# Far-token routing moved to the first attention pass, expert tiles woven into the third, results sent per tile

## The edit

- Far tokens are normalised and routed during the first pass's softmax, and placed before the second pass. GpSimd then scatters them one transfer at a time, each waited for, with the last three rotation doublings between the first ones.
- Layer 0's tiles begin after the second pass: tiles 0 to 2 before the third pass's queries, 3 to 11 around and between its pairs of heads (whose scores now share one set of PSUM banks), 12 and 13 before its softmax, and the rest behind it, with the near tokens' routing between them.
- Each scattered row carries its place. GpSimd sends every finished tile by an indirect DMA to token order, so the gathers become plain loads; far loads, gates and sums run between the last five tiles.
- First weights come from DRAM per tile into a ring of four, in place of the resident array and VectorE's copy. The tile's transpose and its down product have one PSUM bank each instead of two.
- The recurrence's angles are made before the first pass, for all doublings at once.

Helpers whose bodies are only moved are left out; blank lines too.

```diff
...
+GAP1 = 3
+S_FIRST = 4
+S_LAST = S_FIRST + HEADS // 2
+GAP2 = S_LAST + 2
+ROUTE = 7
+FAR_HEAD = 7
+NEAR_ROUNDS = (T0 - 2 - TFAR) // RING
+NEAR_LAST = TFAR + RING * NEAR_ROUNDS
+NEAR_AT = GAP2 + ROUTE
+FAR_TURNS = [(a, min(a + 3, NT)) for a in range(NA, NT, 3)]
+ROW0 = D + 2
+ROW1 = 2 * ROW0
 REST = D + 2
...
+                def load_w(k, c, e):
+                    t = RING * k + c
+                    if not isinstance(t, int) or t >= RING:
+                        sp.wait_ge(sem("h_ready"), t - (RING - 1) + tiles_before(l))
+                    sp.dma_start(w_now[:, c % RING, :], w_fc[:, bass.ds(e, 1), :].rearrange("c e h -> c (e h)")).then_inc(
+                        sem(f"w_loaded{c % RING}"), 16)
...
+                def next_rest(k, c):
+                    sp.wait_ge(sem(f"ys_sent{c % RING}"), 16 * (k + (c // RING + 1 + earlier(l, c % RING))))
+                    load_rest(k + 1, c)
...
+                def load_back(q):
+                    lo, hi = ARRIVAL[q]
+                    for k, y in enumerate((y0, y1)):
+                        sp.dma_start(y[:, lo:hi, :], back[k * N + lo * P:k * N + hi * P, :].rearrange("(j p) c -> p j c", p=P)
+                                     ).then_inc(sem(f"back_loaded{q}"), 16)
+                def wait_sent(tiles):
+                    for r in range(RING):
+                        sp.wait_ge(sem(f"ys_sent{r}"), 16 * len(range(r, tiles, RING)))
...
                 wait_scattered(("far", "all")[l])
                 for c in range(RING):
                     load_tile(0, c)
-                    if l:
-                        load_rest(0, c)
+                e = ids(0, RING)
+                for c in range(RING):
+                    load_w(0, c, e[c])
+                    load_rest(0, c)
+                e = ids(RING, 2)
                 for c in range(RING):
                     step(0, c)
+                    if c >= 2:
+                        load_w(0, c + 2, e[c - 2])
                 whole = (T - RING) // RING
                 if l == 0:
                     turn = (TFAR - RING) // RING
                     rounds(1, turn)
                     wait_scattered("near")
+                    whole = TFAR // RING + 1
                     rounds(turn, whole)
                 else:
                     rounds(1, whole)
-                for t in range(RING * whole, T + RING * (1 - l)):
+                left = range(RING * whole + 2, T)
+                e = ids(left[0], len(left))
+                for t in range(RING * whole, T):
                     if t + RING < T:
                         step(0, t)
-                    finish(0, t - RING)
+                    if t + 2 < T:
+                        load_w(0, t + 2, e[t + 2 - left[0]])
+                    next_rest(0, t - RING)
+                    if l == 0 and t == TFAR + RING:
+                        wait_sent(TFAR)
+                        for q in range(len(CHUNKS["far"])):
+                            load_back(q)
+                if l == 0:
+                    sp.wait_ge(sem("ys_ready"), T0)
+                    load_experts(sp, 1)
+                    wait_sent(T0)
+                    load_back(len(CHUNKS["far"]))
...
+            def scatter_row(g, l, k, j):
+                pool.indirect_dma_start(ROWS[l], bass.IndirectOffsetOnAxis(ap=posu[:, k, j:j + 1], axis=0),
+                                        token_rows[:, j, 0:WIDTH[l]], None).then_inc(sem("scattered_" + g), 16)
+            def send_tile(l, t):
+                r = t % RING
+                pool.wait_ge(sem("ys_ready"), t + 1 + tiles_before(l))
+                where, rows_ = ((back, 2 * N), (out_rows, N))[l]
+                pool.indirect_dma_start(where, bass.IndirectOffsetOnAxis(ap=target[r], axis=0),
+                                        ys[:, r, :], None, bounds_check=rows_ - 1, oob_is_err=False
+                                        ).then_inc(sem(f"ys_sent{r}"), 16)
...
+            for m in range(NPOW - 3):
+                double(m)
+            ready_to_scatter("far", 0)
+            sent = 0
+            for k in range(2):
+                if k:
+                    set_places(NA, NT, N)
+                    pool.wait_ge(sem("places_set"), 3)
+                for j in range(NA, NT):
+                    scatter_row("far", 0, k, j)
+                    sent += 1
+                    if k == 0 and j - NA < 3:
+                        double(NPOW - 3 + j - NA)
+                    pool.wait_ge(sem("scattered_far"), 16 * sent)
+            for t in range(NEAR_AT):
+                send_tile(0, t)
+            ready_to_scatter("near", 0)
+            for k in range(2):
+                for j in range(NA):
+                    scatter_row("near", 0, k, j)
+                if k == 0:
+                    send_tile(0, NEAR_AT)
+                    pool.wait_ge(sem("scattered_near"), 16 * NA)
+                    set_places(0, NA, N)
+                    pool.wait_ge(sem("places_set"), 4)
+            for t in range(NEAR_AT + 1, T0):
+                send_tile(0, t)
+            pool.wait_ge(sem("scattered_near"), 16 * NA * 2)
+            set_places(0, NT, 0)
+            pool.wait_ge(sem("places_set"), 5)
+            ready_to_scatter("all", 1)
+            for j in range(NT):
+                scatter_row("all", 1, 0, j)
             for t in range(T1):
-                r = t % RING
-                pool.wait_ge(sem("ys_ready"), t + 1 + tiles_before(1))
-                pool.indirect_dma_start(out_rows, bass.IndirectOffsetOnAxis(ap=target[:, r:r + 1], axis=0),
-                                        ys[:, r, :], None, bounds_check=N - 1, oob_is_err=False
-                                        ).then_inc(sem(f"ys_sent{r}"), 16)
+                send_tile(1, t)
...
+            def router_far(h):
+                g = h - FAR_HEAD
+                if 0 <= g < len(FAR_TURNS):
+                    lo, hi = FAR_TURNS[g]
+                    act.wait_ge(sem("turned_far"), g + 1)
+                    act.activation(hTr[:, g % 2, 0:(hi - lo) * P], ps[:, 7, 0:(hi - lo) * P], ACT.Identity, scale=modcol[0][:, CB:CB + 1],
+                                   bias=modcol[0][:, SB:SB + 1]).then_inc(sem("hT_far"), 1)
...
+            def gated(q):
+                lo, hi = ARRIVAL[q]
+                act.wait_ge(sem(f"back_loaded{q}"), 16 * 2)
+                for k, y in enumerate((y0, y1)):
+                    for j in range(lo, hi):
+                        ins = act.activation(y[:, j, :], y[:, j, :], ACT.Copy, scale=gate[:, k, j:j + 1])
+                ins.then_inc(sem("gated"), 1)
+            tile_rounds(0, TFAR, NEAR_ROUNDS)
+            for t in range(NEAR_LAST, T0):
+                tiles(0, t, t + 1)
+                if t - NEAR_LAST < len(CHUNKS["far"]):
+                    gated(t - NEAR_LAST)
...
+                def pair(i, banks):
                     for b in range(2):
-                        pe.wait_ge(sem("max_free"), 2 * i + (HEADS * it + b + 1))
+                        pe.wait_ge(sem("max_free"), 2 * i + (HEADS * it + b + (1 if banks == 2 else 2)))
                         for j in range(nj):
-                            mm = pe.matmul(ps[:, 3 * b + j, 0:nw], qs[:, bass.ds(i, 1), j * P:(j + 1) * P],
+                            mm = pe.matmul(ps[:, 3 * (b % banks) + j, 0:nw], qs[:, bass.ds(i, 1), j * P:(j + 1) * P],
                                            ks[:, bass.ds(2 * i + b, 1), 0:nw], start=True, stop=True)
                         mm.then_inc(sem("s_ready"), 1)
+                if it < 2:
+                    with pe.Fori(0, HEADS // 2) as i:
+                        pair(i, 2)
+                else:
+                    with pe.Fori(0, HEADS // 8) as i:
+                        e = ids(RING * i + (S_FIRST - 2), RING)
+                        for c in range(RING):
+                            pair(RING * i + c, 1)
+                            tile(0, i, S_FIRST + c, e[c])
...
+            scores(0)
             attend(0)
-            router0("far")
+            turn_att(0)
+            count("far")
+            pe.wait_ge(sem("counts_read"), 1)
+            next_queries(0)
+            scores(1)
             attend(1)
-            count("far")
+            pe.wait_ge(sem("experts_placed"), 1)
+            pe.wait_ge(sem(f"ld_experts0"), 32)
+            pe.wait_ge(sem("out_gated"), 3)
+            turn_x(0, 0, 0)
+            turn_x(0, 0, 1)
+            tiles(0, 0, 1)
+            turn_att(1)
+            tiles(0, 1, 2)
+            next_queries(1)
+            tiles(0, 2, GAP1)
+            scores(2)
+            tiles(0, S_LAST, S_LAST + 1)
             attend(2)
-            pe.wait_ge(sem("att_done"), 3)
-            for j in range(NA):
-                mm = pe.transpose(ps[:, 5, j * P:(j + 1) * P], att[2][:, j, :], ident[:])
-            mm.then_inc(sem("attT"), 1)
+            tiles(0, GAP2, GAP2 + 1)
+            turn_att(2)
+            tiles(0, GAP2 + 1, GAP2 + 2)
             pe.wait_ge(sem("attT_copied"), 1)
```

(217 more changed lines are left out.)

702 lines of the change are left out of this document (293 added, 409 removed).

## The computation

```python
h = _layernorm(x, axis=-1) * (1 + ca) + sa
x = x + ga * _L0_attn_ref(h, ...)          # 3 passes, 16 heads of 8, windows 256, 281, 309
h = _layernorm(x, axis=-1) * (1 + cb) + sb
x = x + gb * _L0_ffn_ref(h, ...)           # top 2 of 8 experts, 128 -> 512 -> 128, GELU
...
h = _layernorm(x, axis=-1) * (1 + ca) + sa
x = x + ga * _L1_attn_ref(h, ...)          # recurrence over the tokens
h = _layernorm(x, axis=-1) * (1 + cb) + sb
x = x + gb * _L1_ffn_ref(h, ...)           # top 1 of 8 experts, ReLU
```

## The kernel as it stood

| what | before |
|---|---|
| time, median of 3 (lowest to highest) | 546.58 us (546.35 to 547.11) |
| profiled execution: its own time; span in the profile | 546.86 us; 545.1 us |
| mean granted TensorE clock | 0.775 |
| TensorE matmul busy | 357.4 us (66%) |
| VectorE busy | 330.1 us (61%) |
| ScalarE busy | 181.2 us (33%) |
| GpSimd busy | 193.1 us (35%) |
| chain that ended last | TensorE 47%, VectorE 25%, issue 9%, DMA 7%, GpSimd 5%, ScalarE 3% |

### One profiled run, no edit

One profiled execution on the slowest core, in us unless ns is written; L12 is line 12 of the kernel. 1 busy time (PEld: TensorE's weight loads), 2 busy tenths in 40 slices (PEclk: granted clock), 3 DMA queues, 4 the chain that ended last, 5 costly groups with the idle time before them and its releaser, 6 DMA issues.

```text
span 545.1 us, 8658 instructions
## 1 busy us (share of the span) xinstructions
PE 357.4 (66%) x2164; PEld 253.0 (46%) x2165; DVE 330.1 (61%) x974; ACT 181.2 (33%) x376; POOL 193.1 (35%) x341
## 2 busy tenths in 40 slices
PE   0743689656998166899689999991057160089990
PEld 0532233532433132433579999991037150078880
DVE  7787788768600969600676656664469887037680
ACT  1012046410453010554145445445460550034440
POOL 9010000577889700377030000366600005614541
PEclk9975569855799655899779999996577555579996
DMA  2896000000000000011112222232190001233320
GB/s 65 268 369 262 1 0 0 3 0 0 2 0 0 0 0 0 16 53 53 35 58 78 58 63 67 72 93 62 48 329 19 0 1 54 102 81 75 95 54 0
DMA packets 36217, 34.55 MB, mean 63 GB/s; under 512 B 6259, under 2 KB 26949, under 8 KB 36192
## 3 DMA queue, kind: packets, MB, share of 16 engines
q1 hardware_dynamic: 32432, 26.83, 15.9%
q0 software_dynamic: 3712, 7.44, 4.5%
q10 hardware_dynamic: 48, 0.00, 0.0%
HBM read 19.92 MB, written 14.79 MB: 64 GB/s over the span
## 4 chain that ended last, share of the span: by engine, by line
PE 47%; DVE 25%; issue 9%; DMA 7%; POOL 5%; ACT 3%; DVEq 1%; SPq 0%; ACTq 0%; POOLq 0%
PE ps L886 13%; PE ps L1001 10%; PE ps L1012 8%; DMA wide<-back,posu 5%; DVE mx L1488 4%; PE ps L860 4%; PE ps L827 3%; PE ps L875 3%; POOL rows L460 3%; DMA y<-back,posu 1%; DVE stats L1133 1%; PE ps L991 1%; DVE rs_a L1127 1%; DVE rs_a L1126 1%; DVE wide L1698 1%
## 5 line engine op out<-in xcount | busy, mean ns | idle before, releaser
L460 POOL DMA_INDIRECT rows<-token_rows,posu x48 | 48.3, 1005 | 131.3 <-DVE token_rows L1443 60.0
L1612 DVE TENSOR_TENSOR hb<-ps,b_in 128x512 f32<-128x512 f32 x69 | 47.6, 690 | 66.5 <-PE ps L1001 55.9
L1001 PE MATMUL ps<-xsT,w_now 128*128 128x128 f32 x552 | 78.8, 289 | 6.9 <-DVE w_now L1604 2.9
L1001 PEld LDWEIGHTS ps<-xsT,w_now 128*128 128x128 f32 x552 | 70.4, 200 | 12.4 <-issue 5.1
L1012 PE MATMUL ps<-w_out,hg 128*128 x552 | 74.6, 280 | 1.5 <-ACT hg L679 1.2
L886 PE MATMUL ps<-wide,v_now 128*32 128x309 f32 (+2 forms) x256 | 71.5, 419 | 2.9 <-ACT wmod L604 1.7
L1012 PEld LDWEIGHTS ps<-w_out,hg 128*128 128x128 f32 x552 | 68.5, 196 | 1.8 <-issue 1.7
L679 ACT ACTIVATE hg<-hb 128x512 f32<-128x512 f32 x69 | 43.4, 630 | 49.8 <-DVE hb L1612 49.8
L1488 DVE TENSOR_REDUCE mx<-ps 128x512 f32 (+2 forms) x48 | 43.5, 948 | 12.1 <-PE ps L860 12.1
L860 PE MATMUL ps<-feat,qs 128*128 x128 | 38.3, 435 | 13.9 <-DVE mx L1488 9.5
L827 PE MATMUL ps<-identb,stack 128*128 128x128 bf16 x152 | 17.4, 311 | 41.4 <-DVE stack L1323 16.2
(11 more groups left out here) (335 smaller groups left out, 589.5 us busy)
## 6 DMA issues: line engine op xcount, KB each, us to landing
rows<-zeros SPq DMA_DIRECT2D x22, 256.0 KB, 5.2
xs<-rows SPq DMA_DIRECT2D x69, 64.0 KB, 1.9
back<-ys SPq DMA_DIRECT2D x46, 64.0 KB, 1.6
w_in<-in_L_ffn_w_fc SPq DMA_DIRECT2D x1, 2048.0 KB, 10.9
w_in<-in_L_ffn_W SPq DMA_DIRECT2D x1, 2048.0 KB, 8.5
rest<-rows SPq DMA_DIRECT2D x23, 65.0 KB, 1.8
token_rows<-in_L_attn_x SPq DMA_DIRECT2D x1, 832.0 KB, 6.4
wmod<-in_L_wmod SPq DMA_DIRECT2D x2, 384.0 KB, 3.2
```

Source lines behind the costliest of these rows:

```text
L460: pool.indirect_dma_start(ROWS[l], bass.IndirectOffsetOnAxis(ap=posu[:, k, j:j + 1], axis=0), token_rows[:, j, 0:WIDTH[l]], None).then_inc ...
L1001: mm = pe.matmul(ps[:, c % RING, n * P:(n + 1) * P], w_now[:, c % 2, n * P:(n + 1) * P], xsT[:, c % 2, :], start=True, stop=True)
L1612: v.tensor_tensor(hb[:, c % 2, :].rearrange("p (b t) -> p b t", b=NB), ps[:, c % RING, :].rearrange("p (b t) -> p b t", b=NB), b_in[:, l, ...
```

## A guess before measuring

The prediction took the first layer as a chain of three attention passes, expert tiles on TensorE, then gathers. It summed 546.6 - 38 + 9 + 17 + 2 + 17 + 3 = 556.6 us, say 557, 80% range 531 to 577.

## Timing with the edit

New time over old: 1.1475, so slower.

| what | before | after |
|---|---|---|
| time, median (lowest to highest) | 546.47 us (545.20 to 548.29) | 627.56 us (623.64 to 631.00) |
| after / before | | 1.1475, 95% interval 1.1443 to 1.1508 |
| profiled execution: its own time; span | 546.86 us; 545.1 us | 630.42 us; 628.7 us |
| mean granted TensorE clock | 0.775 | 0.779 |

The kernel became about 15% slower, 81 us. The prediction had 557 us with a range of 531 to 577.

A forecast was written before the change was run, and what follows sets the result against it.

The forecast's parts named there:

- The stage behind the third softmax: Third softmax to last results: 32 tiles about 66 us, plus 20, 8 and 4 us, make 98 us, gaining 38 us.
- Routing the far tokens early: First pass: routing and placing far tokens puts about 9 us of small VectorE and ScalarE work on the chain.
- The far scatter and the first tiles: Around pass two: scatter ends near 200 us, so tile 0 waits 17 us; tile operations in the gap add 2 us.
- Tiles between the pairs of scores: Third pass's scores: a pair takes near 4.6 us instead of 2.4, so eight pairs cost 17 us more.
- Layer 1: Second layer: its first weights arrive after its scatter instead of lying in SBUF, costing 3 us.
- Streaming the first weights: Weights from DRAM per tile: priced only in the second layer, where first weights arrive after the scatter, 3 us.
- The forecast's case for a faster kernel: Far scatter keeps ahead of pass two, pairs take 4 us: 17 and 6 us off, 533 us; chance of faster 0.37.

## Afterwards

### Why the prediction was wrong

The main cause of the slowdown: work was moved from one place in each engine's order to another, and in its new place it was still on the chain. The third softmax ended 67 us later (325.78 instead of 258.64 us), the stage behind it, which lost 14 of its 46 tiles and its gathers, kept its length (139.4 us instead of 136.4), and layer 1 lost 13 us more. Three parts were isolated, 39 us together: far gates and sums between the last tiles (20 us off when moved behind them), rotation doublings inside the far scatter (17 us off when done ahead of it) and fewer PSUM banks for layer 1 (6 us off when given back). Undone together they took 627.6 us to 588.6 us. The rest was read from the traces by stage, and was not undone.

- **The stage behind the third softmax, forecast at 98 us, took 139.4 us.** This step failed, and its 41 us are more than half of the miss of 71 us. The forecast added up 32 tiles at 2.05 us, 20 us for all near routing and far gating between them, and 12 us for the last transfers and far normalisation: it treated the other work as a small addition to tiles at full rate. At 2.05 us a tile, an estimate from the tiles in each window (about 12.5, 13 and 7.5) gives about 19 us that were not tiles from 327 to 372 us, 7 us from there to 406 and 32 us from there to 453, and with the 12 us of the last transfers 70 us, where 32 had been forecast. In the first window near LayerNorm, choice and placement made TensorE wait 11.2 us for a bias on VectorE (trace alone). In the second, 13 tiles alone took 34 us, with 7 us of waits for streamed weights. In the last, weights queued behind loads of results cost 5.3 us, and with far gates and sums between them three of the last tiles came 7.6 to 7.8 us apart. VectorE was busy there for only 16.75 of 47 us: its sums waited 2.8 us each time for ScalarE's gates, the next tile's bias came behind the sums, and the next gates behind that tile's nonlinearity. TensorE waited 3.8 to 4.3 us in each turn, the granted clock was 0.67 over the window, and the eight up matmuls of a tile took 1.91 us instead of 1.06. With gates and sums moved behind the last tile, the clock was 0.86 from 406 to 431 us and the kernel was 20 us faster. The last send and load took 12 us from issue to gates where 8 had been forecast.
- **Routing the far tokens early, forecast at 9 us, came with 20.8 us up to the second pass** (10.0 to the end of pass one and 10.8 in the gap behind it). The routing itself was sized about right, by trace alone: 5.2 us inside pass one and, with the doublings out of the gap, 4.6 us in the gap. The sum put two other things at nothing. GpSimd's doublings slowed VectorE's query work in the gap, a cast of 128 x 384 from 0.36 to 1.8 us and the whole from 11.1 to 17.3 us; with the doublings done ahead of the scatter, the gap was 19.6 us instead of 25.8. And pass one's first score came 4.8 us later, of which 3.4 us are the recurrence's angles, made on VectorE ahead of the first queries (trace alone).
- **The far scatter and the first tiles, forecast at 19 us, cost 20.7 us.** Transfers waited for one at a time, with the doublings between them, ended at about 209 us, and tile 0 waited 15.6 us for its rows, where 17 had been forecast. This step was right in its mechanism (each transfer 2.55 us after the one before, forecast 2.6), though both the scatter's end and the moment tile 0 was asked for came some 9 us later than forecast; with the doublings done ahead of the scatter that wait was 0.6 us.
- **Tiles between the pairs of scores, forecast at 17 us, cost 25.6 us with the queries.** The mechanism was right: a pair with a tile took 4.28 us (forecast 4.6) instead of 2.39, 15 us in eight pairs. The sum left out three more tiles of this stage, one behind the first query turn and two around the second, about 2 us each, and the first pairs, where the up matmuls still took about 2 us. No engine was full there (in 57 us TensorE was busy 39 us and VectorE 32), but with one set of banks the two went by turns. With the eight tiles taken out and two sets of banks, the third softmax ended 20.6 us earlier, and the same eight tiles behind it took 18.3 us: the kernel took 626.6 us, the same within its spread. So the place between the pairs gave nothing and took next to nothing.
- **Layer 1, forecast at 3 us, cost 13.5 us.** Only the weights' later arrival was in the sum. The fewer banks were not: the helper for tiles is shared, so layer 1 also went down to them. From the issue of its last scatter to the end it took 83 us instead of 71. With the banks of before, the kernel was 6 us faster; TensorE's waits for VectorE fell from 4.7 to 0.3 us and those for streamed weights rose from 1.7 to 4.7. The rest was not isolated.
- **Streaming the first weights was neutral.** The sum gave it nothing beyond the 3 us in layer 1. With the weights resident and copied by VectorE again, the kernel took 629.5 us, against 627.6.

The forecast's case for a faster kernel (533 us) had a slip of its own: eight pairs at 4 us instead of 4.6 take off 4.8 us, not 6.

Still open: how much of the growth up to the end of pass one (10 us, or 16.8 us with the doublings ahead of the scatter) could be hidden, what the near tokens' routing would cost elsewhere, whether a second bank for layer 0's down product or the second set of banks for the scores would help with the tiles in place, and whether the loads of layer 1's weights slowed the last send. None of these was tried.

By the Trainium skill, page "SBUF — State Buffer", section "Who interferes with whom", VectorE and GpSimd share one pair of SBUF ports under an exclusive lock. The longer casts beside GpSimd's doublings agree with it (1787 ns and 359 ns for the same cast), though no run here shows the lock itself.

### What to carry to other kernels

Work moved into a stage whose engines run in order can cost its full time there. Idle time of the engine that must do it is needed, but it is not enough: in the window of the last tiles VectorE was busy 16.75 of 47 us, and the gates and sums still cost 20 us, because each piece waited for another engine and held up the tile's own step behind it. So before moving work between dependent tiles, write down what it waits for and what stands behind it on its engine, and follow one turn around; if it passes through several engines, the turn's length is the price of a tile. TensorE was busy 25.5 of those 47 us, at a mean granted clock of 0.67. Look, too, at what else a move shifts: the doublings and the angles were not part of the routing, and they cost 6.2 and 3.4 us on VectorE. When a shared helper gives up buffers for the sake of one stage, price every other stage that calls it.

### What the runs showed of the hardware

- VectorE's casts and copies ran two to five times longer beside large GpSimd operations: 1787 ns against 359 ns (cast, 128 x 384), 514 ns against 255 ns (copy, 128 x 384, mean of three). Beside GpSimd's scatters alone, with one transfer issued every 2.6 us or so, the cast took the 359 ns.
- The granted clock was 1.00 in 34 us of tiles alone, and 0.67 in 47 us where TensorE was busy 25.5 us; eight up matmuls took 1.06 us in the one and up to 2.04 us in the other.
- An indirect send of 64 KB landed in 3.21 us in one place and 6.94 us in another, where two large loads had been issued within 1 us of it; whether the loads slowed it was not tried.
